# A four-layer image network on one core: the first image's fp32 normalisation moved to VectorE, and four buffers for the last part of the triangle stage

### What does this kernel compute?

```python
def _L1_conv_ref(x, Wa1, ba1, Wa2, ba2, Wb1, bb1, Wb2, bb2, ln2_g, ln2_b, Wg, bg, Wz, bz):
    a = jax.nn.sigmoid((x @ Wa1 + ba1) * (x @ Wa2 + ba2))
    b = jax.nn.sigmoid((x @ Wb1 + bb1) * (x @ Wb2 + bb2))
    g = jax.nn.sigmoid(x @ Wg + bg)
    z = jnp.einsum('bikc,bkjc->bijc', a, b)
    return g * (_ln(z, ln2_g, ln2_b) @ Wz + bz)

x = x + _L0_conv_ref(_gn(x), ...)      # gated 7x7 convolutions, 8 steps
x = x + _L1_conv_ref(_gn(x), ...)      # x: (4, 128, 128, 128), 16 channels in a and b
x = x + _L2_conv_ref(_gn(x), ...)      # LSTM over the rows
x = x + _L3_conv_ref(_gn(x), ...)      # row recurrence with a convolution of 9 taps
```

### What does the change do?

In the first image `xn` is written by VectorE (`first_norm`) instead of ScalarE; the other images keep it on ScalarE. For the last part the two input slots and two output slots become four each: `xin` serves as two more input slots, and a part of `xh` as two more output slots, with a semaphore for each; the loops over the last part on SyncE, GpSimd and VectorE are unrolled over 16 pairs of tiles. The arithmetic is the same.

```diff
--- before.py
+++ after.py
@@ -949,6 +949,16 @@
 
         NB = NL // 2
         PAIRS = B * NL
+        ENDS = 4
+        spare = xh[:, 0:4 * PT * TILE].bitcast(F32)
+        end_xr = [xin[:, 0, :], xin[:, 1, :], xr[:, 0, :], xr[:, 1, :]]
+        end_xo = [xo[:, 0, :], xo[:, 1, :], spare[:, 0:PT * TILE], spare[:, PT * TILE:2 * PT * TILE]]
+        end_in = [n.sem(f"end_in{k}") for k in range(ENDS)]
+        end_stored = [n.sem(f"end_stored{k}") for k in range(ENDS)]
+
+        def end_tile(slots, m, u):
+            return halves_of(slots[m % ENDS])[:, :, u * TILE // 2:(u + 1) * TILE // 2]
+
         with nc.Block() as block:
             @block.sync
             def _(sp):
@@ -963,6 +973,12 @@
                     if reused:
                         sp.wait_ge(x2_done, i * (2 * PT) + (k - 1) * PT)
                     sp.dma_start(halves_of(xr[:, k, :]), dram_tiles(x1, i, k)).then_inc(r_in[k], 16)
+
+                def end_tiles(v, m):
+                    return dram_tiles(v, (B - 1) * NB + m // 2, m % 2)
+
+                def load_end(m):
+                    sp.dma_start(halves_of(end_xr[m % ENDS]), end_tiles(x1, m)).then_inc(end_in[m % ENDS], 16)
 
                 def store(i, k):
                     sp.wait_ge(x2_done, i * (2 * PT) + (k + 1) * PT)
@@ -987,17 +1003,30 @@
                     load(j + (NB + 1), 1)
                     load_r(j, 1)
                     store(j, 0)
-                with sp.Fori(PAIRS // 2 - NB - 1, PAIRS // 2) as j:
-                    load_r(j, 0)
-                    store(j - 1, 1)
-                    load_r(j, 1)
-                    store(j, 0)
-                store(PAIRS // 2 - 1, 1)
+                BEFORE = PAIRS // 2 - NB - 1
+                load_r(BEFORE, 0)
+                store(BEFORE - 1, 1)
+                load_r(BEFORE, 1)
+                sp.wait_ge(hi_done, B * TILES)
+                sp.wait_ge(xn_done, B * TILES)
+                load_end(0)
+                load_end(1)
+                store(BEFORE, 0)
+                load_end(2)
+                store(BEFORE, 1)
+                load_end(3)
+                for m in range(NL):
+                    sp.wait_ge(x2_done, (B - 1) * TILES + (m + 1) * PT)
+                    sp.dma_start(end_tiles(x2, m), halves_of(end_xo[m % ENDS])).then_inc(end_stored[m % ENDS], 16)
+                    if m + ENDS < NL:
+                        load_end(m + ENDS)
                 sp.wait_ge(st_done, B * TILES)
                 sp.dma_start(stats2, st[:, :, :].rearrange("c (b t) s -> c b (t s)", b=B)).then_inc(st_stored, 16)
                 sp.wait_ge(st_stored, 16)
                 for k in range(2):
-                    sp.wait_ge(stored[k], 16 * PAIRS // 2 + 16)
+                    sp.wait_ge(stored[k], 16 * (PAIRS // 2 - NB) + 16)
+                for k in range(ENDS):
+                    sp.wait_ge(end_stored[k], 16 * NL // ENDS)
 
             @block.gpsimd
             def _(pool):
@@ -1010,21 +1039,23 @@
                         nc.gpsimd.tensor_tensor(plane_tile(xl, j, tt), halves_of(xn[:, tt, :]),
                                                 plane_tile(xh, j, tt), ALU.subtract).then_inc(lo_done, 1)
 
-                def gated(i, tt):
-
-                    T = (B - 1) * TILES + (i * (2 * PT) + tt)
-                    k, u = divmod(tt, PT)
-                    pool.wait_ge(lifted, i * (2 * PT) + (tt + 1))
+                def gated(m, u):
+
+                    tile = m * PT + u
+                    pool.wait_ge(lifted, tile + 1)
                     if u == 0:
-                        pool.wait_ge(stored[k], (B - 1) * (16 * NB) + i * 16 + 16)
-
-                    pool.wait_ge(st_done, T - 3)
-                    nc.gpsimd.tensor_tensor(slot_tile(xo, k, u), halves_of(xn[:, tt, :]), plane_tile(gate, i, tt),
-                                            ALU.mult).then_inc(o_done, 1)
-
-                with pool.Fori(0, NB) as i:
-                    for tt in range(2 * PT):
-                        gated(i, tt)
+                        if m < 2:
+                            pool.wait_ge(stored[m], (B - 1) * (16 * NB) + 16)
+                            pool.wait_ge(st_done, (B - 1) * TILES)
+                        elif m >= ENDS:
+                            pool.wait_ge(end_stored[m % ENDS], 16 * (m // ENDS))
+                            pool.wait_ge(st_done, (B - 1) * TILES + (m - ENDS + 1) * PT)
+                    nc.gpsimd.tensor_tensor(end_tile(end_xo, m, u), halves_of(xn[:, tile % (2 * PT), :]),
+                                            plane_tile(gate, m // 2, tile % (2 * PT)), ALU.mult).then_inc(o_done, 1)
+
+                for m in range(NL):
+                    for u in range(PT):
+                        gated(m, u)
 
             @block.tensor
             def _(pe):
@@ -1137,7 +1168,7 @@
 
             @block.scalar
             def _(act):
-                def hi(b, i, k, start=False):
+                def hi(b, i, k, start=False, own=False):
 
                     act.wait_ge(x_in[0], 16)
                     if not start:
@@ -1149,8 +1180,9 @@
                         shift = coef[:, bass.ds(b, 1), 1:2].rearrange("c a s -> c (a s)")
                         nc.scalar.activation(plane_tile(xh, i, k * PT + u), slot_tile(xin, k, u), ACT.Identity,
                                              bias=shift, scale=scale).then_inc(hi_done, 1)
-                        nc.scalar.activation(halves_of(xn[:, k * PT + u, :]), slot_tile(xin, k, u), ACT.Identity,
-                                             bias=shift, scale=scale).then_inc(xn_done, 1)
+                        if not own:
+                            nc.scalar.activation(halves_of(xn[:, k * PT + u, :]), slot_tile(xin, k, u), ACT.Identity,
+                                                 bias=shift, scale=scale).then_inc(xn_done, 1)
 
                 def sig(b, i, k, first):
                     for u in range(PT):
@@ -1180,12 +1212,12 @@
                                          scale=DESCALE * DESCALE).then_inc(ab_done, 1)
 
                 def batch(b, first=False, last=False):
-                    hi(b, 0, 1, start=first)
+                    hi(b, 0, 1, start=first, own=first)
                     sig(b, 0, 0, first)
                     with act.Fori(1, NB) as i:
-                        hi(b, i, 0)
+                        hi(b, i, 0, own=first)
                         sig(b, i - 1, 1, first)
-                        hi(b, i, 1)
+                        hi(b, i, 1, own=first)
                         halve(b * NGR + i - 1)
                         sig(b, i, 0, first)
                         group(b, i - 1)
@@ -1220,7 +1252,7 @@
 
                 act.sem_inc(ab_done, 1)
                 act.sem_inc(al_done, 1)
-                hi(0, 0, 0, start=True)
+                hi(0, 0, 0, start=True, own=True)
                 batch(0, first=True)
                 with act.Fori(1, B - 1) as b:
                     batch(b)
@@ -1346,9 +1378,21 @@
                         nc.vector.scalar_tensor_tensor(znl[:, cols], zps[:, cols], SA, znh[:, cols],
                                                        ALU.mult, ALU.subtract).then_inc(znl_done, 1)
 
+                def first_norm(i, k, start):
+
+                    if not start:
+                        dve.wait_ge(lo_done, i * (2 * PT) + (k - 1) * PT)
+                    dve.wait_ge(x_in[k], i * 16 + 16)
+                    for u in range(PT):
+                        nc.vector.tensor_scalar(halves_of(xn[:, k * PT + u, :]), slot_tile(xin, k, u), coef[:, 0, 0:1],
+                                                coef[:, 0, 1:2], ALU.mult, ALU.add).then_inc(xn_done, 1)
+
                 def batch(b, first=False):
                     def tiles(i, start):
 
+                        if first:
+                            first_norm(i, 0, start)
+                            first_norm(i, 1, start)
                         for tt in range(2 * PT):
                             if not first:
                                 leave(b - 1, i, tt, start)
@@ -1369,15 +1413,28 @@
                 batch(0, True)
                 with dve.Fori(1, B) as b:
                     batch(b)
-                for tt in range(2 * PT):
-                    add(B - 1, 0, tt)
-                    if tt:
-                        stat(B - 1, 0, tt)
-                with dve.Fori(1, NB) as i:
-                    for tt in range(2 * PT):
-                        add(B - 1, i, tt)
-                        stat(B - 1, i, tt)
-                stat(B - 1, NB, 0)
+                def end_add(m, u):
+
+                    if u == 0:
+                        dve.wait_ge(end_in[m % ENDS], 16 * (m // ENDS + 1))
+                    dve.wait_ge(o_done, (B - 1) * TILES + m * PT + u + 1)
+                    nc.vector.scalar_tensor_tensor(end_tile(end_xo, m, u), end_tile(end_xo, m, u), DESCALE,
+                                                   end_tile(end_xr, m, u), ALU.mult, ALU.add).then_inc(x2_done, 1)
+
```

(14 more changed lines are left out.)

### What did one profiled run look like?

How to read it: one execution, slowest core, us unless ns; L and a number is a source line. 1 busy time by engine, 2 the same in 40 slices (tenths; PEclk the granted TensorE clock), 3 DMA queues, 4 the chain that set the end, 5 groups by cost and what they waited for, 6 DMA issues and landing times. The chain is left out here.

```text
span 2763.3 us, 49668 instructions
## 1 busy us (share of the span) xinstructions
PE 2393.1 (87%) x16276; PEld 1655.2 (60%) x16276; DVE 1906.2 (69%) x3652; ACT 1666.6 (60%) x3116; POOL 897.9 (32%) x956
## 2 busy tenths in 40 slices
PE   5999999678836767665699999999996999999999
PEld 1333333233314544443588888888885788888887
DVE  6666756566623878887477766677766777777777
ACT  3666666565657867763577777777775333333333
POOL 2222221000023424326333333333331444444444
PEclk9999999899968989886799999999998999999999
DMA  8788755899932757556433333333333233233231
GB/s 301 231 250 237 227 154 144 318 384 382 369 106 84 262 180 264 188 185 219 150 121 118 125 137 137 137 126 116 122 137 126 100 107 117 99 117 115 102 115 56
DMA packets 283657, 481.09 MB, mean 174 GB/s; under 512 B 15922, under 2 KB 149570, under 8 KB 269250
## 3 DMA queue, kind: packets, MB, share of 16 engines
q1 hardware_dynamic: 150066, 412.71, 42.2%
q10 hardware_dynamic: 133520, 67.51, 8.7%
HBM read 292.34 MB, written 168.95 MB: 167 GB/s over the span
## 5 line engine op out<-in xcount | busy, mean ns | idle before, releaser
L1505 PE MATMUL lstm_z<-lstm_hs,lstm_wr 128*128 128x256 f32 x2048 | 485.4, 380 | 0.0
L1505 PEld LDWEIGHTS lstm_z<-lstm_hs,lstm_wr 128*128 128x128 f32 x2048 | 370.0, 191 | 42.8
L1547 ACT ACTIVATE lstm_z<-lstm_z,lstm_bias 128x256 f32<-128x256 f32 x768 | 320.8, 443 | 24.8 <-PE lstm_z L1505 8.0
L1594 DVE TENSOR_TENSOR lstm_prod<-lstm_z,lstm_cell_gate 128x512 f32<-128x512 f32 x256 | 177.0, 692 | 219.2 <-ACT lstm_cell_gate L1547 219.2
L1660 POOL TENSOR_TENSOR lstm_xl<-lstm_xn,lstm_xh 128x512 f16<-128x512 f32 x128 | 176.6, 1381 | 450.1 <-ACT lstm_xh L1557 450.1
L1499 PE MATMUL lstm_z<-lstm_xh,lstm_wh 128*128 128x256 f16 x1024 | 279.7, 273 | 13.2 <-POOL lstm_xl L1660 13.2
L1499 PE MATMUL lstm_z<-lstm_xl,lstm_wh 128*128 128x256 f16 x1024 | 279.7, 273 | 0.0
L1499 PE MATMUL lstm_z<-lstm_xh,lstm_wl 128*128 128x256 f16 x1024 | 279.7, 273 | 0.0
L542 PE MATMUL dw_gate<-dw_xe,dw_vt 128*64 128x512 f32 x512 | 242.5, 596 | 23.7 <-DMA dw_xo<-dw_xe 20.0
L1010 POOL TENSOR_TENSOR tri_xl<-tri_xn,tri_xh 128x512 f32 x128 | 159.8, 1249 | 266.5 <-ACT tri_xn L1152 266.3
L542 PE MATMUL dw_gate<-dw_xo,dw_vt 128*64 128x512 f32 x512 | 242.5, 596 | 0.0
(11 more groups left out here) (282 smaller groups left out, 6549.0 us busy)
## 6 DMA issues: line engine op xcount, KB each, us to landing
dw_xq<-in_x_quads_dram SPq DMA_DIRECT2D x32, 1152.0 KB, 8.7
hf<-dw_bt ACTq DMA_DIRECT2D x64, 512.0 KB, 4.4
mix_hin<-hf SPq DMA_DIRECT2D x64, 512.0 KB, 5.6
mix_xin<-in_x_mix_dram SPq DMA_DIRECT2D x64, 512.0 KB, 6.7
tri_xin<-x SPq DMA_DIRECT2D x64, 512.0 KB, 3.5
tri_xr<-x SPq DMA_DIRECT2D x64, 512.0 KB, 4.3
x<-tri_xo SPq DMA_DIRECT2D x64, 512.0 KB, 3.1
lstm_xin<-x SPq DMA_DIRECT2D x32, 1024.0 KB, 8.8
```

The source lines that it names most:

```text
L1505: return nc.tensor.matmul(z[q][r % 2][:, g * N:(g + 1) * N], wr[:, GATE_W[g], :], hs[:, q, :], start=False, stop=True, skip_group_check=True)
L1547: return nc.scalar.activation(out, z[q][s][:, g * N:(g + 1) * N], fn, bias=bc[:, GATE_W[g]:GATE_W[g] + 1], scale=DESCALE)
L1594: nc.vector.tensor_tensor(prod[:, q, :, :].rearrange("c a n -> c (a n)"), z[q][s][:, 0:2 * N], cg[:, q, :, :].rearrange("c a n -> c (a n)" ...
```

### How long did it take before?

| | us |
|---|---|
| median of 3 runs | 2774.8 (2772.95 to 2776.03) |
| the profiled execution's own time | 2765.01 |
| its span | 2763.3 |
| busy TensorE, VectorE, ScalarE, GpSimd | 2393.1, 1906.2, 1666.6, 897.9 |
| triangle: first normalisation to the last add's start | 794.7 to 1312.6 |

### What was predicted before the run?

ScalarE bounds the first image, then a loop through VectorE and TensorE; load and store waits hold the last part, then VectorE and DMA. Savings of 17 + 8 = 25 us from 2774.8 give 2750 us, range 2742 to 2762.

### What happened to the run time?

New time over old: 0.9899, so faster.

| | before | after |
|---|---|---|
| median, us | 2775.41 (2772.95 to 2782.73, 4 runs, one more than the forecast had) | 2747.24 (2746.8 to 2752.81, 4 runs) |
| ratio | | 0.9899, 95% interval 0.9876 to 0.9921 |
| span of the profiled execution | 2763.3 | 2746.0 |

A forecast was written before the change was run, and what follows sets the result against it.

The forecast's parts named there:

- ScalarE as the limit of the first image: Triangle stage's first image: ScalarE, busy 73.33 of 78 us, sets the pace; four activations fewer a round save at most 22.4 us.
- The next limit in the first image: First image: the loop halve, VectorE's multiply, TensorE's projections and back holds the round at 7.4 us, saving 17 us.
- eight such rounds: First image: 8 rounds of four tiles, each 2.1 us shorter, save 17 us.
- VectorE has room: First image: VectorE, busy 10.98 of 78 us, can take the 32 normalisations.
- The route by which the prediction saw the kernel slower: VectorE's normalisation and GpSimd's subtract block each other, the denser end stretches adds and transfers: about 2782 us; slower, chance 0.02.
- Two waits in the last part, both removed: Last part: four buffers instead of two remove VectorE's load waits and GpSimd's store waits, saving 8 us.
- the new round of four tiles: Last part: a round goes from 8.38 to 7.3 us, saving 7 x 1.1 = 8 us.
- VectorE and GpSimd slow each other: Last part: VectorE, 55.37 busy of 74 us, remains, its adds drawn out while GpSimd multiplies; no separate size given.

### Why was the prediction right, and where a step of it was off?

**The main cause.** The kernel became 28.2 us faster (2775.41 to 2747.24) because ScalarE, which set the pace of the triangle stage's first image, handed over a good quarter of its work there (its busy time fell from 73.33 to 53.47 us) to VectorE, which was busy 10.98 of 78 us, and because the last part of that stage no longer waits for its own loads and stores. With VectorE's normalisation in the first image alone the kernel took 17.2 us less than before (ratio 0.9938, 0.9916 to 0.9961), with the four buffers of the last part alone 10.0 us less (0.9964, 0.9948 to 0.998); the medians differ by 16.8 and 7.6 us. The forecast was 2750 us, from gains of 17 and 8 us.

**ScalarE as the limit of the first image: right, and shown.** The argument was a busy share, 73.33 of 78 us, and a round of 9.53 us from one copy of half of the projections (the halve) to the next, of which four activations at 0.70 us each would go. With the change made but with ScalarE still doing these activations for nothing, the first image took 80.0 us again, as before, and the whole gain of that part was gone; after the change it takes 62.0 us. So it is ScalarE's time that counts, not that the fp32 input `xn` comes from another engine. Nor is it TensorE's granted clock by itself: over the six full rounds that was 0.85 of full before, 1.00 after, and 0.85 again with ScalarE's work put back. The Trainium skill, "TensorE: Matmul & The Clock Gate", Part 1, has the clock set by how busy TensorE has lately been. The traces agree: after the change TensorE was busy 35.60 of 42.02 us in these rounds, all at 2.4 GHz; with nothing but ScalarE's load put back it was busy 39.29 of 55.39 us, and the mean of the two levels, 1.2 and 2.4 GHz, was 0.85.

**The next limit in the first image: wrong.** The prediction expected the loop from ScalarE's halve over VectorE's multiply to TensorE's projections to hold the round of four tiles at 7.4 us, above the 6.73 that ScalarE alone would need. It argued from TensorE's busy time at the old clock of 0.85. The clock rose to 1.00 with the pace, the loop did not become the limit, and the round came to 7.00 us: TensorE's wait for VectorE's product, 16.1 us over the image before, was 1.2 us after. ScalarE is still the busiest engine, 38.80 of 42.02 us; in a round it is idle only before sigmoids of the gate, 0.17 and 0.34 us, until TensorE's gate product is there. So the time above ScalarE's own is a wait of 0.5 us for another product than the one forecast. That a lighter ScalarE would shorten the round further was not tested. The old round was misjudged as well: 9.53 us was the longest of six, their mean was 9.22. Without four activations that leaves 9.22 - 4 x 0.70 = 6.42 us of ScalarE's time, and with the two waits of 0.5 us about the 7.00 measured.

So a full round gained 2.22 us, near the 2.1 that was forecast, but both terms of that difference were 0.3 to 0.4 us too long, and that they cancelled is luck. So is part of the total: the prediction counted eight such rounds, and there are six full ones. They make 13.3 us, and the start of the image up to the first halve gave 4.4 more (15.0 to 10.6 us): 17.7 of the 18.0 us, where 17 was forecast.

**VectorE has room: right.** It needed 39.02 of 62 us. The route by which the prediction saw the kernel slower, VectorE's normalisation and GpSimd's subtraction holding each other up, did begin: a normalisation takes 0.53 us at best and 1.39 us at worst, beside a subtraction, and 0.95 on average. But four of them take 3.60 us of a 7.00 us round and end 0.2 us before ScalarE's halve ends, which VectorE's multiply needs anyway. GpSimd waits about 2.1 us a round for the first of them, and neither ScalarE nor TensorE for long.

**Two waits in the last part, both removed: right, with its size too small.** The last part went from 74.4 to 63.3 us, 11.1 us, where 8 were forecast. The mis-sized term is the new round of four tiles, forecast at 7.3 us, without a sum behind it, and measured at 6.70; the old round was taken as 8.38 us where the mean was 8.25. Seven rounds shorter by 1.55 us make 10.9 of the 11.1 us. Both kinds of slot (a buffer of two tiles) are needed for the whole gain. With four output but two input slots that part took 69.8 us, with four input but two output slots 73.9 us. So the line that showed VectorE waiting 1.3 to 1.5 us a round for a load did not say that loads were the limit: with these waits gone GpSimd still waited for stores, 10.3 us in all, VectorE waited for GpSimd, and the time stayed.

**What holds the last part now: VectorE and GpSimd slow each other.** After the change both are busy without a gap. Cutting VectorE's statistics to 16 of 512 columns (0.68 to 0.16 us) moved the part only from 63.3 to 62.8 us, since the add stretched from 1.15 to 1.66 us. Cutting the adds to 16 columns moved it to 49.9 us, with GpSimd's multiply at 1.27 instead of 1.67 us. An add and a multiply thus take 1.68 us a pair, with full statistics beside them or short ones. The prediction named this effect and left it unpriced.

The Trainium skill, "SBUF — State Buffer", Terms, calls the port pair of VectorE and GpSimd exclusive and held for a full instruction. The Trainium skill, "GPSIMD Engine Reference", section 1, ties the contention to VectorE instructions with two SBUF inputs or in a two-port mode. With the second the trace agrees: the add has two inputs and stretches, the statistics have one and stay at 0.68 us beside any multiply. The normalisation of the first image has one input too and does stretch, from 0.55 to 1.38 us beside a subtraction; in which mode it ran no row shows. With the first the trace agrees in the direction but not in the size: in strict turns the pair would need 0.60 + 1.22 = 1.82 us by their start-to-start distances when the other is idle, and 1.68 was measured, so 0.14 us of a pair overlap here.

**What the spans alone would have told wrongly.** The two profiled executions differ by 17.3 us, the medians by 28.2. The difference is in stretches that the change does not touch, 6.2 us in mix (the stage before) and 5.2 in images two to four. Both vary from profile to profile by 12 us and more, without regard to the change: mix took 272.6 to 286.5 us in all, images two to four 348.4 to 360.7; with the four end buffers alone, the first image being as before, they took 356.5 us, after the change 353.6. Why they vary was not looked into.

### What carries over to other kernels?

When an engine is busy for a whole stretch, price the move of its work at its start-to-start distance (0.70 us here, not the 0.80 us of its duration), as the most that can come back: 32 moved activations gave 18.0 of 22.4 us. Check the next limit at the clock that the faster pace may bring (0.85 to 1.00 of full in these rounds). A wait for a load and a wait for a store in one round of double buffers can both hold the round at nearly the same length: relieve both, or most of the gain stays away (0.5 us from more input slots alone, 4.6 from more output slots alone, 11.1 from both). Where VectorE and GpSimd both work with two inputs from SBUF, the on-chip memory, price the pair together, and do not hope to gain from lighter statistics between them. Do not take a one-input instruction as free of this either: the statistics were, the normalisation was not.

### What did the hardware show that was not expected?

A two-input add over 16 columns took mostly 0.70 to 0.83 us on VectorE beside GpSimd's multiplies, and 0.15 us once they were done; one-input statistics over 16 columns took 0.16 us beside such multiplies. So more than half a microsecond of the short add was waiting for GpSimd: beside these multiplies its length hardly matters.

An add over 512 columns beside these multiplies has no length of its own: 0.67 us where GpSimd is idle, 1.15 us with full statistics before it, 1.66 us with statistics over 16 columns before it. The pace of the pair, 1.68 us, stayed the same in both.
